# A kernel of attention and gated experts: transposes in 64-row tiles, attention values beside the scores, and a pair in four steps

## The edit

All transposes but that of the second normalization are cut into two row tiles: rows 0 to 63 and rows 64 to 127 are each turned by an instruction of its own, with 64 moving columns of the identity, into two different PSUM banks. Queries, keys, inner activations and probabilities are turned in one stretch at the start of a step; values, reciprocals and scores follow one another in another stretch. A pair goes through four steps (s, v = i - 1, u = i - 2, d = i - 3) in place of five, so the second normalization is made in the step of the values. B becomes a two-bank tensor T, which holds in turn the turned probabilities, values and reciprocals, the output projection and the down product; the turned inner activations stand in A. Their high and low parts are made by two copies on ScalarE and two subtractions on VectorE as before, but split by the halves of the rows, and the down product is one run of 18 matmuls. In the steps of the loop, a one-column matmul (`hold`) stands ahead of the transposes of the probabilities and of the inner activations. The orders of all engines change with this. Lines taken away stand in the kernel above and are left out here.

```diff
         PT = sb("PT", [P, 2, 2, 2, 2, S])
+        TILE = 64
         RB = sb("RB", [P, 2, 8, HD])
...
         A = stack.enter_context(nc.psum_tensor("A", [P, NG, 512], F32))
...
+        T = stack.enter_context(nc.psum_tensor("T", [P, 2, 512], F32))
         U = [bank("U0"), bank("U1")]
...
         NGU = 3 + PIECES * KC
...
+        PREP_BANKS = [U[0], U[1], T[:, 1, :]]
...
...
+            return dict(ld=i + 4, ln=i + 1, s=i, v=i - 1, u=i - 2, d=i - 3)
         FILL = 5
...
+        LAST = PAIRS + 3
         NONE = [range(0)] * 3
...
...
+            def row_tiles(bank_of, src_of, n):
+                for j in range(n):
+                    for i in range(2):
+                        rows = slice(TILE * i, TILE * i + TILE)
+                        m = pe.transpose(bank_of(i, j), src_of(rows, j), ident[rows, rows])
+                return m
+            def hold(cell):
+                pe.matmul(cell, ident[0:TILE, :], ident[0:TILE, 0:1], start=True, stop=True)
+            def queries_t(p):
+                row_tiles(lambda i, j: A[:, 2 + i, j * TILE:(j + 1) * TILE],
+                          lambda rows, j: xn1[rows, j, :, :].rearrange("p g c -> p (g c)"), 2).then_inc(q_t, 1)
+                row_tiles(lambda i, j: A[:, 2 + i, 2 * TILE:3 * TILE],
+                          lambda rows, j: CS[rows, :, :, :].rearrange("p g a d -> p (g a d)"), 1).then_inc(k_t, 1)
             def score_tiles(p):
...
                             m = pe.matmul(o, QT[rows, hp, b, :], KT[rows, :, b, :], start=True, stop=True)
                 m.then_inc(scores, 1)
...
+            def probs_t(p):
+                pe.wait_ge(probs, 2 * p + 2)
+                if not isinstance(p, int) or p > 0:
+                    pe.wait_ge(x1_ready, p)
+                else:
+                    pe.wait_ge(prep_lo, NGU)
+                if not isinstance(p, int) or p > 2:
+                    pe.wait_ge(final, p - 2)
+                if not isinstance(p, int):
+                    hold(T[:, 0, 0:1])
+                row_tiles(lambda i, j: T[:, i, j * TILE:(j + 1) * TILE],
+                          lambda rows, j: PR[rows, j // 4, (j % 4) * P:(j % 4 + 1) * P], 2 * NG).then_inc(p_t, 1)
             def values(p):
...
                 for b in range(2):
                     for g in range(NG):
...
+                        o = T[32 * g:32 * g + 32, 0, 0:D].rearrange("p (hp b t) -> p b hp t", hp=2, b=2)[:, b, :, :]
+                        m = pe.matmul(o, VB[:, b, g, :, :].rearrange("p h d -> p (h d)"), PT[:, b, g // 2, g % 2, :, :],
                                       start=True, stop=True)
                 m.then_inc(pv_done, 1)
+            def recs_t(p):
+                row_tiles(lambda i, j: T[:, i, D + j * TILE:D + (j + 1) * TILE],
+                          lambda rows, j: RB[rows, j, :, :].rearrange("p h d -> p (h d)"), 2).then_inc(r_t, 1)
             def up_piece(q, j):
                 if j == 0:
                     pe.wait_ge(x2_lo, q + 1)
...
+                if j >= 2:
                     pe.wait_ge(au_ready, 4 * q + j - 1)
                 o = U[j % 2][:, 0:WID[j]]
                 cols = slice(OFF[j], OFF[j] + WID[j])
                     m = pe.matmul(o, X2_lo[:, k, :], WU_hi[:, k, cols], start=False, stop=(k == KC - 1))
                 m.then_inc(up_done, 1)
...
+            def inner_t(q):
+                pe.wait_ge(aw_ready, 2 * q + 2)
+                if not isinstance(q, int):
+                    hold(A[:, 0, 0:1])
+                row_tiles(lambda i, j: A[:, i, j * TILE:(j + 1) * TILE],
+                          lambda rows, j: AW[rows, j * P:(j + 1) * P], FC).then_inc(a_t, 1)
+            def down_all(q):
+                o = T[:, 0, 0:D]
+                for c in range(FC):
                     pe.matmul(o, AT_hi[:, c, :], DN_hi[:, c, :], start=(c == 0), stop=False)
                     pe.matmul(o, AT_hi[:, c, :], DN_lo[:, c, :], start=False, stop=False)
                     m = pe.matmul(o, AT_lo[:, c, :], DN_hi[:, c, :], start=False, stop=(c == FC - 1))
...
+                m.then_inc(down_done, 1)
             def prepare(place):
...
                             mm = pe.transpose(tb[:, c * P:(c + 1) * P], DN_raw[:, c, which * P:(which + 1) * P], ident[:, :])
                     mm.then_inc(prep_t, 1)
...
+            def step(ld, ln, s, v, u, d, prep):
+                if u is not None:
+                    pe.wait_ge(xn2_ready, u + 1)
+                    if first(u, 0):
+                        pe.wait_ge(prep_lo, NU)
+                    else:
+                        pe.wait_ge(au_ready, 4 * u)
+                if s is not None:
+                    pe.wait_ge(xn1_ready, s + 1)
+                    pe.wait_ge(cs_ready, s + 1)
                     if not isinstance(s, int) or s > 0:
                         pe.wait_ge(sub_ready, 2 * s)
...
+                if u is not None:
                     for k in range(KC):
                         mm = pe.transpose(U[0][:, k * P:(k + 1) * P], xn2[:, k * P:(k + 1) * P], ident[:, :])
                     mm.then_inc(x2_t, 1)
+                if s is not None:
+                    queries_t(s)
+                if d is not None:
+                    inner_t(d)
+                if v is not None:
+                    probs_t(v)
+                if u is not None:
+                    up_piece(u, 0)
+                    up_piece(u, 1)
+                prepare(prep[0])
+                if v is not None:
+                    pe.wait_ge(pt_ready, v + 1)
+                    pe.wait_ge(v_in, 64 * v + 64)
+                    pe.wait_ge(rb_ready, v + 1)
+                if s is not None:
+                    pe.wait_ge(kt_ready, s + 1)
+                if d is not None:
+                    pe.wait_ge(a_lo, d + 1)
+                if v is not None:
+                    values(v)
+                    recs_t(v)
+                if s is not None:
+                    score_tiles(s)
+                prepare(prep[1])
+                if u is not None:
+                    up_piece(u, 2)
                 if v is not None:
                     pe.wait_ge(on_ready, v + 1)
...
                     for h2 in range(2):
...
+                        mm = pe.matmul(T[:, 1, 0:D], ON[:, h2, :, :].rearrange("p b t -> p (b t)"), WCT[:, h2, :],
                                        start=(h2 == 0), stop=(h2 == 1))
                     mm.then_inc(wc_done, 1)
+                if u is not None:
+                    up_piece(u, 3)
+                if d is not None:
+                    if v is None:
+                        pe.wait_ge(final, d)
+                    down_all(d)
                 prepare(prep[2])
             pe.wait_ge(ident_ready, 1)
...
             schedule(pe, step)
...
             def q_evac(p):
                 act.wait_ge(k_t, p + 1)
...
+                act.activation(QT[:, :, :, :].rearrange("p hp b t -> p b hp t"),
+                               A[:, 2:4, 0:2 * TILE].rearrange("p b (hp t) -> p b hp t", hp=2), ACT.Copy).then_inc(qt_ready, 1)
             def k_evac(p):
                 for a in range(2):
...
+                    m = act.activation(KT[:, a, :, :], A[:, 2:4, 2 * TILE:3 * TILE], ACT.Copy, scale=own[:, a:a + 1])
                 m.then_inc(kt_ready, 1)
             def exps(p, b):
                 act.wait_ge(sub_ready, 2 * p + b + 1)
                 act.activation(PR[:, b, :], SM[:, b, :], ACT.Exp, scale=SCALE).then_inc(probs, 1)
...
+            def p_evac(p):
+                act.wait_ge(p_t, p + 1)
+                for b in range(2):
+                    m = act.activation(PT[:, b, :, :, :, :].rearrange("p n gg hp t -> p (n gg hp t)"), T[:, b, :], ACT.Copy)
+                m.then_inc(pt_ready, 1)
             def tanh(q, j):
                 act.wait_ge(up_done, 4 * q + j + 1)
+                if j == 0:
+                    act.wait_ge(lg_ready, q + 1)
                 if j % 2 == 0 and (not isinstance(q, int) or q > 0):
                     act.wait_ge(gw_ready, 2 * q + j // 2 - 1)
                 act.activation(GT[:, j * PW:(j + 1) * PW], U[j % 2][:, 0:PW], ACT.Copy).then_inc(gate_ready, 1)
                 act.activation(TH[:, j % 2, :], U[j % 2][:, 0:PW], ACT.Tanh, scale=0.5).then_inc(tanh_ready, 1)
...
+            def inner_evac(q):
+                act.wait_ge(a_t, q + 1)
+                for b in range(2):
+                    act.activation(AT_hi[:, :, b * TILE:(b + 1) * TILE],
+                                   A[:, b, 0:FC * TILE].rearrange("p (c t) -> p c t", c=FC), ACT.Copy).then_inc(a_hi, 1)
             def prepare(place):
                 for n in place:
...
                     src = unit_bank(n)[:, 0:P] if units[n][0] == "wc" else unit_bank(n)
                     act.activation(units[n][2], src, ACT.Copy).then_inc(prep_hi, 1)
...
+            def step(ld, ln, s, v, u, d, prep):
+                if u is not None:
+                    act.wait_ge(x2_t, u + 1)
```

(134 more changed lines are left out.)

192 lines of the change are left out of this document (7 added, 185 removed).

## What the kernel has to compute

```python
x = x + _L0_xattn_ref(_layernorm(x), ctx_512, ctx_512, Wc, bc)
x = x + _L0_ffn_ref(_layernorm(x), gate_weight, gate_up_proj, down_proj, merge_groups, dominant_experts)

# attention: 16 heads of 16, keys and values shared by groups of 4 heads
scores = jnp.einsum('bghsd,bgtd->bghst', qh, kh) * scale
probs = jax.nn.softmax(scores, axis=-1)
out = jnp.einsum('bghst,bgtd->bghsd', probs, vh)
return out.reshape(b, s, D_MODEL) @ Wc.T + bc

# experts: router of 32, top 8, merged into 8 groups of inner width 96
probs = jax.nn.softmax(jnp.einsum('th,eh->te', x, gate_weight), axis=-1)
top_val, top_idx = jax.lax.top_k(probs, TOP_K)
top_val = top_val / jnp.sum(top_val, axis=-1, keepdims=True)
w_tg = jnp.einsum('tk,tkg->tg', top_val, jax.nn.one_hot(merge_groups[top_idx], G))
gate, up = jnp.split(jnp.einsum('th,goh->tgo', x, gate_up_proj[dominant_experts]), 2, axis=-1)
y = jnp.einsum('tgi,ghi->tgh', jax.nn.silu(gate) * up, down_proj[dominant_experts])
return jnp.einsum('tg,tgh->th', w_tg, y)
```

## Where the time went without the edit

| what | before |
|---|---|
| median of 3 runs | 401.92 us (398.84 to 401.93) |
| the profiled execution | 401.46 us, span 399.7 us |
| PE busy | 376.0 us (94%), x3730 |
| PEld (weight loads, beside PE) busy | 336.9 us (84%) |
| DVE busy | 344.8 us (86%), x1138 |
| ACT busy | 219.9 us (55%), x658 |
| POOL busy | 227.4 us (57%), x339 |
| chain that ended last | PE 87%, DVE 5%, issue 2%, SPq 2%, POOL 1%, DMA 1%, ACT 1% |
| DMA | 14.59 MB, mean 37 GB/s |
| mean granted TensorE clock | 0.987 of full speed |

### Profiler output for the unedited kernel

How to read it: one execution, slowest core, us unless ns; L and a number is a source line. 1 busy time by engine, 2 the same in 40 slices (tenths; PEclk the granted TensorE clock), 3 DMA queues, 4 the chain that set the end, 5 groups by cost and what they waited for, 6 DMA issues and landing times.

```text
span 399.7 us, 12550 instructions
## 1 busy us (share of the span) xinstructions
PE 376.0 (94%) x3730; PEld 336.9 (84%) x3730; DVE 344.8 (86%) x1138; ACT 219.9 (55%) x658; POOL 227.4 (57%) x339
## 2 busy tenths in 40 slices
PE   1777989999999999999999999999999999999995
PEld 1555878889989988889989988889988999999984
DVE  2887899999999999999999999999999999896751
ACT  2554566555565666555556666555556566655430
POOL 2513266666555566666555566666555566555552
PEclk9997999999999999999999999999999999999998
DMA  7712101111111111111111111111111111001000
GB/s 182 172 41 41 24 10 35 33 36 36 36 20 23 36 36 33 33 36 36 36 23 27 29 36 34 34 34 36 36 32 24 23 21 22 19 18 21 14 13 29
DMA packets 54869, 14.59 MB, mean 37 GB/s; under 512 B 44962, under 2 KB 54850, under 8 KB 54850
## 3 DMA queue, kind: packets, MB, share of 16 engines
q1 hardware_dynamic: 52130, 13.65, 15.8%
q10 hardware_dynamic: 2720, 0.71, 0.8%
HBM read 10.14 MB, written 4.19 MB: 36 GB/s over the span
## 4 chain that ended last, share of the span: by engine, by line
PE 87%; DVE 5%; issue 2%; SPq 2%; POOL 1%; DMA 1%; ACT 1%; POOLq 0%; DVEq 0%
PE U L388 12%; PE U L390 11%; PE U L389 11%; PE B L504 7%; PE B L365 7%; PE A L406 6%; PE A L405 6%; PE A L404 6%; PE B L397 5%; PE A L353 5%; PE A L374 4%; PE A L336 2%; PE A L477 2%; PE U L494 2%; DMA GU_raw<-in_L_ffn_gate_up_proj 1%
## 5 line engine op out<-in xcount | busy, mean ns | idle before, releaser
L388 PE MATMUL U<-WU_hi,X_hi 128*128 128x384 f32 (+1 forms) x256 | 96.3, 376 | 1.1 <-DVE X_lo L771 0.9
L389 PE MATMUL U<-WU_lo,X_hi 128*128 128x384 f32 (+1 forms) x256 | 87.4, 342 | 0.0
L390 PE MATMUL U<-WU_hi,X_lo 128*128 128x384 f32 (+1 forms) x256 | 87.4, 341 | 0.0
L830 POOL TENSOR_TENSOR GW<-GT,WG 128x384 f32<-128x384 f32 x64 | 52.9, 827 | 52.6 <-DVE WG L763 52.6
L550 ACT ACTIVATE GT<-U 128x192 f32<-128x192 f32 x128 | 42.8, 335 | 65.1 <-PE U L390 63.7
L796 POOL TENSOR_TENSOR rs<-ag,half 128x1 f32<-128x1 f32 x64 | 35.1, 549 | 62.8 <-DVE ag L618 62.8
L834 POOL TENSOR_TENSOR AW<-AU,GW 128x384 f32<-128x384 f32 x64 | 64.3, 1004 | 6.2
L543 ACT ACTIVATE PT<-B 128x512 f32<-128x512 f32 x64 | 38.9, 608 | 31.6 <-PE B L365 31.6
L406 PE MATMUL A<-DN_hi,AT_lo 128*128 128x256 f32 x192 | 54.4, 283 | 0.0
L404 PE MATMUL A<-DN_hi,AT_hi 128*128 128x256 f32 x192 | 54.4, 283 | 0.0
L405 PE MATMUL A<-DN_lo,AT_hi 128*128 128x256 f32 x192 | 54.3, 283 | 0.0
(11 more groups left out here) (81 smaller groups left out, 850.4 us busy)
## 6 DMA issues: line engine op xcount, KB each, us to landing
out<-X SPq DMA_DIRECT2D x32, 128.0 KB, 1.7
X<-in_x SPq DMA_DIRECT2D x28, 128.0 KB, 2.1
VB<-in_ctx SPq DMA_DIRECT2D x128, 16.0 KB, 2.1
GU_raw<-in_L_ffn_gate_up_proj SPq DMA_DIRECT2D x8, 192.0 KB, 4.6
CTX<-in_ctx SPq DMA_DIRECT2D x28, 32.0 KB, 1.8
DN_raw<-in_L_ffn_down_proj SPq DMA_DIRECT2D x8, 96.0 KB, 2.9
X<-in_x ACTq DMA_DIRECT2D x1, 256.0 KB, 2.9
WC_raw<-in_L_xattn_Wc ACTq DMA_DIRECT2D x4, 64.0 KB, 4.4
```

Source lines behind the costliest of these rows:

```text
L388: pe.matmul(o, X2_hi[:, k, :], WU_hi[:, k, cols], start=(k == 0), stop=False)
L389: pe.matmul(o, X2_hi[:, k, :], WU_lo[:, k, cols], start=False, stop=False)
L390: m = pe.matmul(o, X2_lo[:, k, :], WU_hi[:, k, cols], start=False, stop=(k == KC - 1))
L830: pool.tensor_tensor(GW[:, cols].rearrange("p (g i) -> p g i", i=I), GT[:, cols].rearrange("p (g i) -> p g i", i=I), WG[:, n * h:(n + 1) * ...
```

## Forecast, written ahead of the run

The closed loop was to bound a step at 10.8 us, above VectorE's 10.6 and TensorE's 10.5. Thirty-two steps give 346 us, saving 13, plus about 2 from filling and draining: span 385, time 387, 8 in 10 between 373 and 402.

## Timing with the edit

New time over old: 1.314, so slower.

The changed kernel takes 527.8 us (median of 4 runs, 522.4 to 529.3) against 401.4 us before: 1.314 times as long (95% interval 1.303 to 1.325), 126 us more. Where the runs of a kernel split, the longer ones at a lower granted clock, the faster ones are compared.

The account below looks back on a forecast made before the run.

Parts of the forecast that it names:

- TensorE sets the pace before, VectorE is close behind: Steady steps of the kernel before: TensorE busy in all 11.20 us of a step, VectorE in 10.43.
- The closed loop lasts 10.8 us: One step's path through up pieces, output projection, GpSimd, second normalization and 3.9 us of VectorE work: 10.8 us with hand-overs.
- VectorE's work stays the same: VectorE in a changed step: still 10.43 us plus small gaps, making it the second limit at about 10.6.
- Halves in different rows run at once and save 0.9 us a step: 19 of 21 transposes a step, halved: 0.05 to 0.06 us a pair against 0.10 whole, about 0.9 us off TensorE.
- The clock: Granted clock in the changed kernel: the prediction mentions no change and gives it no term.
- One stage less saves 2 us of filling and draining: Pipeline ends outside the 32 steps: one stage less saves about 2 of 41 us.
- The way to be slower: Halves don't overlap and the tighter loop adds waits: 11.7 us a step, about 415 us; slower by over 1%: 0.14.
- Its own term for the halves: Transposes in the slower case: each half needs its own 128-column load, costing 1 us more rather than 0.9 less.

## Looking back

### Why the prediction was wrong

The prediction was 387 us, faster; the kernel before takes 401.4 and the changed one 527.8 us. The main cause: in four steps a pair's second normalization is the end of VectorE's list in one step, and its transpose is the first thing TensorE does in the next, so nearly all of VectorE's work stands in one loop with TensorE. A step takes 13.53 us at full clock in place of 11.20. TensorE sits idle 2.3 us in it, and behind that gap the granted clock fell to half, for up to 6.7 us, in 22 of 23 steady steps. With the gap filled by useless products the changed kernel took 472.3 us at a clock of 0.985, so 55.5 of the 126 us are the clock and 71 the loop; with a pair in five steps again and all tiles kept it took 441.3 us.

- **TensorE sets the pace before, VectorE is close behind.** Right: 11.20 us busy of 11.20, and 10.43. VectorE had only 0.77 us a step to spare, and that warning was underrated.
- **The closed loop lasts 10.8 us.** This step failed. The prediction saw the loop, but counted 3.9 us of VectorE work in it and took the way to the second normalization from TensorE and GpSimd (up pieces, gate copy, weights, root). In VectorE's order the score maxima and subtractions, the residual, the statistics and the first normalization all stand ahead of the normalized rows. Measured at full clock: 3.45 us from the transpose to the router's logits, 9.65 us of VectorE's list to the end of the normalized rows, 0.43 us to the transpose, 13.53 in all. Cutting the two score maxima to half of their keys took 0.45 us from VectorE and 0.40 to 0.46 from the step (with whole transposes, 461.8 us against 477.8), which shows that this list is the limit. At 2.33 us more for each of 32 steps that is an estimate of 75 us; 71 remained with the gap filled. The list is the limit in this order only: with the statistics moved ahead VectorE had 0.6 us less to do, but TensorE also waited 0.46 us for GpSimd, and the step stayed at 13.65 us.
- **VectorE's work stays the same.** Wrong in time: 1138 instructions in both, but busy 11.5 us a step instead of 10.43. Of the 1.1 us, 0.66 are one instruction: the second normalized rows took 1.07 us against 0.41 before, as GpSimd's weighted product ran at the same moment (200.49 to 201.48, the rows from 200.56 to 201.63). Where the order was changed so that GpSimd stood idle when they began, they took 0.40 us. The Trainium skill, "SBUF — State Buffer", section "SBUF: two separate sides", says that VectorE and GpSimd share a pair of ports, which an instruction that needs it holds for its whole length while the other engine's is blocked. The trace agrees in part: the rows took longer and ended just after GpSimd's product, but only 0.15 us after it, less than the 0.41 us that they take alone; GpSimd's times in a trace are rough. The other 0.4 us are spread over the list.
- **Halves in different rows run at once and save 0.9 us a step.** The saving failed. In the new trace 14 half tiles take 0.70 us (189.84 to 190.54), 0.05 each, so a pair costs 0.10, what a whole transpose costs. With whole transposes in the same schedule TensorE was busy 11.33 us a step, with halves and their two holding matmuls 11.24: 0.09 us saved. Why the halves gain so little was not shown. A candidate is the load of the weights: the score matmuls, from which the overlap was inferred, load 64 columns each, and a half tile loads 128, as a whole one does. The Trainium skill, "TensorE: Matmul & The Clock Gate", section "LDWEIGHTS (loading the stationary operand)", says that it's the 128 columns that matter, not the rows; the trace agrees, with a median load of 140 ns for 64 rows and 142 ns for 128. That the load is what sets the pace of the halves doesn't follow from this.
- **The clock.** The prediction put it at nothing: another 55 us. Before, it held at 1.00 in the steady steps, in which TensorE never idled. Filling the gap brought it back (472.3 us), and so, nearly, did whole transposes with the gap left as it was (477.8 us, clock 0.978, a fall in 2 of 23 steady steps). So the gap is needed for most of the falls, and the row tiles, or the holding matmuls that go with them, make them frequent. What decides in a single step is open: in another order ten steps in a row kept the full clock with tiles and a gap of 1.7 us.
- **One stage less saves 2 us of filling and draining.** Not seen. Outside the stretch from the first to the last transpose of second normalized rows the kernel before spent 54.6 us, and the changed one with its gap filled 54.4 us.
- **The way to be slower.** The prediction named no overlap of halves and a tighter loop, but at 11.7 us a step and 415 us; both the loop and the clock were missing in size. Its own term for the halves, 1 us more, on 11.20 us already gives 12.2 us a step and an estimate of 431 us.

Open: with five steps 40 us remain (12.3 us a step against 11.2). Letting the transpose wait for less gave 440.8 us, and moving the inner activations' transposes behind the first up piece as well gave 449.5 us; each time another wait appeared. VectorE is busy 10.95 to 11.0 us a step in these, and the idle time is spread over hand-overs at the step's boundary. The cost lies in what those runs kept of the change, the new orders, the single tensor T and the tiles; no single part was shown to cost it.

### What to carry to other kernels

When a pipeline is made one stage shorter, write down for each engine what is last in its step and first in its next, and add up the whole list between them, not the operations that seem to belong to the path: an engine that is busy 93% of a step has little room to be in a loop. Price row tiles from rows of the same shape, not from other tiles that happen to be small. A gap of 2 us on TensorE may cost twice, as it did here, once as a gap and again in the clock of what follows it, so read the granted clock by stretches as soon as a change brings a gap.

### What the runs showed of the hardware that was not expected

- With a 2.3 us gap and 1.65 us of 64-row transposes behind it the granted clock fell to 0.50 in 22 of 23 steady steps (mean 0.854); with the same gap and 1.8 us of whole transposes it stayed up in 21 of 23 (mean 0.978).
- With a gap of 1.7 us and 64-row transposes it fell in 9 of 23 steady steps, with whole ones in 1 of 23.
- Useless matmuls in the gap made the kernel 55.5 us faster.
- The same VectorE instruction took 0.41 or 1.07 us, the longer time where a GpSimd product of 1 us had just begun.
